# Score runs shared between VectorE and ScalarE, and high parts ahead of the unit's own work, in an attention and FFN layer

**Trace summary.** How to read it: one execution, slowest core, us unless ns; L and a number is a source line. 1 busy time by engine, 2 the same in 40 slices (tenths; PEclk the granted TensorE clock), 3 DMA queues, 4 the chain that set the end, 5 groups by cost and what they waited for, 6 DMA issues and landing times.

```text
span 4050.9 us, 55321 instructions; the slowest of 8 cores (4018.9 to 4050.9 us)
## 1 busy us (share of the span) xinstructions
PE 3782.9 (93%) x17318; PEld 1716.5 (42%) x17318; DVE 2889.9 (71%) x4554; ACT 954.1 (24%) x2126; POOL 713.5 (18%) x612
## 2 busy tenths in 40 slices
PE   7999799979699799979999599999999999999998
PEld 2444344434244344334444344444444444444443
DVE  5518788877887897878866555555688887666765
ACT  3421222121221111434531233333322330000000
POOL 0001001111011112122100333333334431000000
PEclk9999899989899899989999699999999999999999
DMA  7859556787576769786673256667799986947643
GB/s 212 249 176 306 158 148 182 226 241 243 156 217 201 234 219 313 226 291 230 220 243 108 112 191 230 221 231 236 236 272 259 260 263 195 297 155 232 221 152 134
DMA packets 335169, 880.50 MB, mean 217 GB/s; under 512 B 38432, under 2 KB 38688, under 8 KB 322336
## 3 DMA queue, kind: packets, MB, share of 16 engines
q1 hardware_dynamic: 239952, 608.48, 48.9%
q0 software_dynamic: 54784, 197.16, 15.6%
q10 hardware_dynamic: 40144, 71.33, 4.7%
HBM read 744.70 MB, written 132.13 MB: 216 GB/s over the span
## 4 chain that ended last, share of the span: by engine, by line
PE 55%; DVE 19%; DMA 13%; DVEq 6%; issue 4%; ACT 2%; SPq 1%; ACTq 0%; POOL 0%; POOLq 0%
PE bank L785 11%; PE bank L786 11%; DVE pair L933 6%; PE bank L805 5%; PE bank L806 5%; PE bank L724 5%; PE bank L725 5%; PE bank L726 5%; DVE ab L964 4%; DMA kv<-k_h 4%; DMA kv<-v_h 4%; DVEq L932 3%; DVE ab L884 2%; DVE sc L936 2%; PE pair L785 2%
## 5 line engine op out<-in xcount | busy, mean ns | idle before, releaser
L724 PE MATMUL bank<-ws,xs 128*128 128x512 bf16 x3072 | 1180.0, 384 | 165.1 <-DVE ws L905 143.0
L725 PE MATMUL bank<-ws,xs 128*128 128x512 bf16 x3072 | 1180.1, 384 | 0.0
L726 PE MATMUL bank<-ws,xs 128*128 128x512 bf16 x3072 | 1178.7, 384 | 0.0
L724 PEld LDWEIGHTS bank<-ws,xs 128*128 128x128 bf16 x3072 | 303.0, 99 | 565.1 <-issue 219.4
L726 PEld LDWEIGHTS bank<-ws,xs 128*128 128x128 bf16 x3072 | 303.8, 99 | 373.2 <-issue 18.7
L725 PEld LDWEIGHTS bank<-ws,xs 128*128 128x128 bf16 x3072 | 303.0, 99 | 357.6 <-issue 11.0
L1053 DVE TENSOR_SCALAR qa<-fw,th 128x1024 bf16<-128x1024 f32 x352 | 265.2, 753 | 214.2 <-PE pair L806 87.2
L964 DVE SCALAR_TENSOR_TENSOR ab<-kv,sc,ab 128x128 f32<-128x128 f32 x1440 | 392.2, 351 | 30.6 <-DMA kv<-v_h 30.4
L805 PE MATMUL bank<-q,hid 128*128 128x512 bf16 x1056 | 400.7, 379 | 7.9 <-DVE q L1055 3.1
L806 PE MATMUL bank<-q,hid 128*128 128x512 bf16 x1056 | 400.7, 379 | 0.0
L933 DVE TENSOR_TENSOR pair<-ab,kv 128x1024 f32<-128x1024 f32 (+1 forms) x296 | 322.3, 1089 | 91.5 <-DMA kv<-k_h 67.1
(11 more groups left out here) (121 smaller groups left out, 4705.8 us busy)
## 6 DMA issues: line engine op xcount, KB each, us to landing
fw<-w SPq DMA_DIRECT2D x352, 512.0 KB, 6.5
gam<-w SPq DMA_DIRECT2D x176, 512.0 KB, 6.6
kv<-k_h POOLq DMA_DIRECT2D x168, 512.0 KB, 10.3
kv<-v_h POOLq DMA_DIRECT2D x168, 512.0 KB, 6.7
xs<-xs_h SPq DMA_DIRECT2D x56, 1024.0 KB, 14.8
gam<-w SPq DMA_DIRECT2D x176, 256.0 KB, 5.9
sg_h<-sg ACTq DMA_DIRECT2D x88, 256.0 KB, 6.1
sg<-sg_h SPq DMA_DIRECT2D x88, 256.0 KB, 6.8
```

The costliest lines, as they stand in the source:

```text
L724: e.matmul(bk, xs_ap(tb, 0, j), w_ap(ci, 0), start=(i == 0), stop=False)
L725: e.matmul(bk, xs_ap(tb, 0, j), w_ap(ci, 1), start=False, stop=False)
L726: m = e.matmul(bk, xs_ap(tb, 1, j), w_ap(ci, 0), start=False, stop=(i == n - 1))
```

**Timings so far.**

| what | value |
| --- | --- |
| time, median of 3 runs | 4053.49 us |
| profiled execution, its own time | 4052.24 us |
| its span, slowest core | 4050.9 us |
| TensorE (PE) busy | 3782.9 us, 93% |
| VectorE (DVE) busy | 2889.9 us, 71% |
| ScalarE (ACT) busy | 954.1 us, 24% |
| GpSimd (POOL) busy | 713.5 us, 18% |

**Task.**

```python
q = _rmsnorm(x @ wq.T + bq, gq); k = _rmsnorm(x @ wk.T + bk, gk); v = x @ wv.T + bv
idx = (np.arange(L)[None, :] - shifts[:, None]) % L       # 16 shifts of the sequence
k_sh = k[:, idx]; v_sh = v[:, idx]
q_all = jnp.stack([q] + [jnp.roll(q, c, axis=-1) for c in CHANNEL_SHIFTS], axis=0)
scores = jnp.einsum('cblhd,bslhd->blhsc', q_all, k_sh) * scale
attn = jax.nn.softmax(jnp.einsum('blhsc,c->blhs', scores, w_mix[0]), axis=-1)
out = jnp.einsum('blhs,bslhd->blhd', attn, v_sh).reshape(B, L, H * D) @ wo.T + bo
x = _layernorm(x + out)
# FFN: ternary weights, hidden = sigmoid(x @ q(w1).T) * (x @ q(w2).T), x = _layernorm(x + hidden @ q(w3).T)
```

**Patch.** In a slot with at most four pieces ScalarE writes their high parts before it does the work of the unit before (`unit_work`); with more pieces the order stays. Every fourth score run has its product written by VectorE into a PSUM pair of its own, `pair2`, which takes banks 4 and 5; ScalarE sums it with one activation per block and head, with its accumulator. The planner prices such a run at 0.62 in place of 1.1 per block. All projection units ahead of the output projection's last stretch now take four banks in turn.

```diff
+def by_act(i):
+    return i % 4 == 3
+RD = {}
+RD_END = []
+for _st in range(4):
+    for _i in range(NR):
+        if by_act(_i):
+            RD[(_st, _i)] = len(RD)
+    RD_END.append(len(RD))
-BG = ([("sc", st, i, C_SC * RUNS[i][4] + 0.3) for st in range(4) for i in range(NR)]
+BG = ([("sc", st, i, (0.62 if by_act(i) else C_SC) * RUNS[i][4] + 0.3) for st in range(4) for i in range(NR)]
...
-    bank = [es.enter_context(nc.psum_tensor("bank%d" % i, [128, 512], F32))[:] for i in range(6)]
+    bank = [es.enter_context(nc.psum_tensor("bank%d" % i, [128, 512], F32))[:] for i in range(4)]
+    pair2 = es.enter_context(nc.psum_tensor("pair2", [128, 1024], F32))
+    bank += [pair2[:, 0:512], pair2[:, 512:1024]]
...
-        return u % 6 if u < 96 or u >= NL0 else u % 4
+        return u % 6 if u >= NL0 else u % 4
...
...
+            if (st, i) in RD:
+                if RD[(st, i)] >= 1:
+                    e.wait_ge(ac_rd, RD[(st, i)])
+                e.tensor_tensor(pair2[:, 0:512 * n], ap(ab[st % 2], t0 * 512, [[1, 512 * n]]),
+                                ap(kv, (r % KVN) * KVB * 512 + b0 * 512, [[1, 512 * n]]), ALU.mult).then_inc(dv_s, 1)
+                return
...
         def soft_a(st):
             s3 = ap(sc, st * 512, [[64, 8], [16, 4], [1, 16]])
+            e.wait_ge(ac_rd, RD_END[st])
...
+        def run_sum(st, i):
+            gi, b0, si, t0, n = RUNS[i]
+            e.wait_ge(dv_s, st * NR + i + 1)
+            for b in range(n):
+                for h in range(4):
+                    x = pair2[:, b * 512 + h * 128:b * 512 + (h + 1) * 128]
+                    m = e.activation(x, x, ACT.Copy,
+                                     accum_out=ap(sc, st * 512 + ((t0 + b) * 4 + h) * 16 + si, [[1, 1]]))
+            m.then_inc(ac_rd, 1)
...
+            few = u is not None and len(FEEDS[u]) <= 4
+            if few:
+                for k in FEEDS[u]:
+                    high(k)
             if pu is not None:
                 unit_work(pu)
-            if u is not None:
+            if u is not None and not few:
                 for k in FEEDS[u]:
                     high(k)
...
+                elif kind == "sc" and (st, i) in RD:
+                    run_sum(st, i)
```

More of the change, by code:

```diff
@@ L501, in build_nc @@
     dv_s = sem("dv_s")
+    ac_rd = sem("ac_rd")
     ac_pr = sem("ac_pr")
```

**Forecast.** From 400 to 1400 us TensorE was taken to wait on VectorE's late low parts. VectorE's 80 and 50 us of relief were to win back 65 of TensorE's 142 us, FFN unchanged: 3988 us, range 3930 to 4050.

**Outcome.** Run time went down by 1.4%.

The changed kernel takes 0.9859 of the time before, 95% interval 0.9817 to 0.9901: three runs of 3994.65, 3996.51 and 4000.35 us against four runs of 4047.27 to 4053.49 us, a gain of about 57 us (40 to 74 by the interval). On this chip cores of one die or of both sometimes run at a lower granted clock whatever the kernel; such runs are left out of every ratio and time here, and the one trace that has such a fall (of the third experiment: cores 0, 1, 6 and 7 at 0.81 through the whole score stage, core 3 from about 1340 us) is read on core 3 as a sign and not as proof.

What follows compares the result with a forecast made beforehand.

Steps and rivals of the forecast that it cites:

- The mechanism: Score stage, 400 to 1400 us: VectorE, late with low parts of the weights, gets back some 130 us; TensorE regains 65 us.
- The order of ScalarE's work: Slots of at most four pieces: high parts ahead of the square end VectorE's waits of about 1.6 us; 50 us counted.
- the 80 us of reduces: Score stage: 74 of VectorE's 296 reduces, at 1.08 us each, leave VectorE, 80 us in all.
- this would delay some high parts: Score stage: ScalarE, taking on 260 us of sums, trails VectorE and delays some high parts; no separate size.
- The prediction's strongest way to a slower kernel: Ten-piece slots' high parts come some 5 us later and four banks stall TensorE: about 4075 us; slower was given 0.06.
- the time freed ends the scores earlier: Planner: more of the cheaper runs go into a slot, so part of the relief becomes earlier scores; no size.
- A little under half: Score stage: share of TensorE's 142 us loss counted as won back, 65 us.
- TensorE's loss of 142 us: 400 to 1400 us: 4650 matmuls would fit, 3988 ran; the missing 662 are a loss of 142 us.
- the 130 us that VectorE was to gain: Score stage: 80 us of reduces and 50 us of shorter waits, in a stage where VectorE is 81% busy.
- Four banks in place of six: PSUM banks: four allow VectorE less lag than six and could stall TensorE during bursts of scores; no separate size.
- estimated at about 3.5 us: ScalarE's sums: about seven activations a run, each 0.31 us plus a 0.19 us accumulator read; 260 us in all.

Runs made afterwards that it cites:

- the third experiment: The whole change, but with the planner pricing every score run as in the kernel before; ratio 0.9801 (0.9732 to 0.9871), runs of 3962.66 and 3985.14 us.

**Why the prediction was right.**

The prediction was 3988 us with a range of 3930 to 4050, within 2% as the likeliest; about 3996 us was measured, 0.9859 of the time before. The mechanism and the sum came out; what each of its two parts is worth by itself did not, and that the two errors offset one another is luck.

**The main cause.** Between 400 and 1400 us VectorE writes the low parts of the weights that TensorE waits for at the start of a strip, and it was late with them. The change gives VectorE time there in two ways, by moving sums to ScalarE and by letting ScalarE write high parts earlier. TensorE's wait on low parts fell from 114.7 to 75.9 us, and it runs 4207 matmuls in that stretch in place of 3988, 47 us of the 57 us gained. Each way gains without the other: the new order alone took 37 us off, and the moved sums alone, at the planner's old prices and so with the same score runs in every slot, about 48 us. With the whole change but a reduce of the same size put back on VectorE after each moved run, the kernel took 4043.65 and 4046.59 us in place of about 3996, and TensorE's wait on low parts went from 75.9 to 100.6 us. That shows that it is VectorE's time that counts.

**The order of ScalarE's work** was to give VectorE 50 us. With that alone VectorE's wait for high parts of weights fell, as the mean of the eight cores, from 107.4 to 57.8 us, and that for pieces of x by another 10 us; the kernel took 0.9908 of the time before, 37 us less. The size of 50 us was right for the weights and left out x. Each us that VectorE got back here was worth about six tenths of a us of the time: 37 / 59.

**The sums moved to ScalarE** gave the 80 us of reduces as foretold (320.4 to 240.6 us; 72 runs moved, not the 74 that the prediction counted), but with the new prices and the old order they alone bring only 0.9956, about 18 us. Two things eat the rest.

First, ScalarE now trails VectorE. The prediction said that this would delay some high parts but took nothing off for it by name; with the sums and the old order VectorE's wait rose from 106.7 to 136.1 us, 29 us of the 80. The timeline of the changed kernel shows one ten-piece slot (start, length, engine and instruction, idle before and its releaser):

```profile
1020.68 1.23 DVE L953 TENSOR_TENSOR pair<-ab,kv 128x1024 f32<-128x1024 f32 x1 [0.16 <-issue]
...
1022.01 0.26 ACT L1279 ACTIVATE pair<-pair 128x128 f32<-128x128 f32 x1 [8.47 <-DVE pair L953]
...
1024.26 0.62 ACT L1350 ACTIVATE gam<-gam 128x512 f32<-128x512 f32 x1
...
1025.48 0.58 ACT L1230 ACTIVATE bank<-ev 128x512 f32<-128x512 f32 x1
...
1026.09 2.17 ACT L1256 ACTIVATE ws<-stg 128x512 bf16<-128x512 f32 x4
...
1026.81 2.50 DVE L922 TENSOR_TENSOR ws<-stg,ws 128x512 bf16<-128x512 f32 x4 [4.30 <-ACT ws L1256]
...
1027.65 0.58 PE L741 MATMUL bank<-ws,xs 128*128 128x512 bf16 x1 [12.35 <-DVE ws L922]
```

The last score run of the slot before was ScalarE's. From 1022.01 to 1024.26 us it sums, then it does two absolute values and the square, and VectorE stands for 4.30 us. The prediction's strongest way to a slower kernel was such a delay, some 5 us in a ten-piece slot; it is there, but it only thins the gain.

Second, the planner. The lower price of a moved run makes it put more runs into a slot (for the first quarter of the scores, slots 25 to 38 of the plan hold 64 runs in place of 59, and slots 43 to 48 none in place of seven), so that the time freed ends the scores earlier and is filled again before low parts that follow. The prediction named this without a size. With the sums alone and the old prices the kernel took 0.9882 (0.9850 to 0.9915) in place of 0.9956 (0.9939 to 0.9973): the new prices cost 0.9956 / 0.9882, about 0.7% or 30 us. With both parts and the old prices it took 0.9801 (0.9732 to 0.9871) against 0.9859; these intervals overlap, and that TensorE's wait on low parts was 27.4 in place of 75.9 us in its trace is a sign only. The lower price is not below what a moved run of two blocks costs VectorE (0.62 x 2 + 0.3 = 1.54 us in the plan, a product of 1.23 us in the trace). My reading, argued and not shown, is that the old price's surplus covered what the planner counts too low elsewhere, such as VectorE's waits in the slots of ten pieces.

**A little under half of TensorE's loss of 142 us** was to come back, 65 us, which is also half of the 130 us that VectorE was to gain. That half was a guess, and the measured 47 us of that stage are a third. By the same half the order's 50 us would have been worth 25 us and the reduces' 80 us 40 us; alone they measured 37 and 18 us. An underrated term stood against an overrated one, with two losses that had no price, and so the sum came within 8 us of the 57 us gained.

**Four banks in place of six** were feared to stall TensorE. On the kernel before, that change alone gave 4058.3 us in one run, inside the 4052.43 to 4061.44 us of before beside it, with 3.3 us of waits for a bank: no large effect seen. With the moved sums and the old order TensorE waited 9.5 us for banks at the new prices, and not at all at the old ones, so the fear was right in kind, and a few of the 30 us above may lie there; no run separates them.

**A gap costs more than its length.** After the idle 12.35 us in the timeline above, TensorE came back at a granted clock of 0.50 (1027.65 to 1031.44 us), the lower of its two levels (1.2 and 2.4 GHz): ten matmuls followed one another about every 0.43 us where 0.21 us is usual a few us later, some 2 us more. In the Trainium skill, the page "TensorE: Matmul & The Clock Gate", section "Part 1: The HAM clock gate (the "warmup" mystery)", gives 1.2 GHz for an idle array and 2.4 GHz for a busy one. This trace agrees.

**What to carry to other kernels.**

When an engine is late for another's input, first look at what stands ahead of that input in program order on every engine of the chain: moving independent operations ahead of waiting ones took 37 us off here at no cost in work. Work moved to an idle engine makes that engine follow the first one, so put what others wait for ahead of it, and count the new lag. If a planner packs work by price, a cheaper price can spend the relief, as it did here for about 30 us; try the old price first, until the waits that were to vanish are gone. A net change of a wait can hide two opposite ones: as the mean of the eight cores VectorE's wait for high parts, weights and x together, fell by 35 us, while the order alone took 59 us off it and the sums alone added 29 us.

**What the runs showed that I had not expected.**

ScalarE sums faster than I had worked out. A run of two blocks was estimated at about 3.5 us, from 0.31 us for an activation and 0.19 us for an accumulator read; it took 2.25 us (1022.01 to 1024.26), 0.28 us a pair, since the read overlaps the activations around it, and the activation within PSUM takes 0.26 us. In the Trainium skill, the page "ScalarE: Activation LUTs", section "What ACT_TABLE_LOAD costs", gives 186 ns and 0.833 ns an element for an ACTIVATE with immediate scale and bias; this kernel's sums give neither as an operand, and the estimate from that page would be 0.186 + 128 x 0.000833 = 0.29 us. The trace's 0.26 us is a little below it.

The parts add up as ratios: order alone times sums alone is 0.9864 with the new prices, where both together measured 0.9859, and 0.9908 x 0.9882 = 0.9791 with the old ones, where both measured 0.9801. The intervals of the two measured ratios, 0.4% and 0.7% either way, are wider than these differences.
